# Twelve-row strips, ScalarE moments and an outer bias in a graph layer with gated experts

## The chip, the cores and the metric

The kernel runs on one core of a Trainium2 chip. The metric is the device time of one execution in microseconds. The kernel before takes 369.93 us, the median of three runs (369.87 to 371.19).

## The reference

There are 1250 nodes with 512 features, 40000 edges sorted by `dst`, and two layers. Only the first one is touched:

```
x = x + gnn(layernorm(x)):   h = relu(xn @ W1 + b1) @ W2 + b2          (512 -> 256 -> 512)
                             agg = segment_sum(h[dst], src)            (one row of h per edge)
                             return h + agg
x = x + ffn(layernorm(x)):   gates = softmax(x @ Wg + bg) - 0.25 * sigmoid(x @ Wt + bt), kept where >= 0, normalised
                             sum over 8 experts of gate_e * (x @ We_e + be_e)      (each 512 x 512)
```

`dst` is 1250 times the square of a uniform number, cut to an integer. Low rows therefore have most edges: the first 25 rows have 5657 of them by expectation, the last 25 about 400. The bias vectors are random, not zero.

## The kernel before

**The aggregation as a matrix.** h + agg is (I + A) h, where A counts the edges from row d to column s. A is never multiplied with h but with the hidden layer r = relu(...) of 256 columns, and W2 comes after: (I + A) r W2 + deg b2, where deg is the row sum of I + A. The 1250 nodes are ten tiles of 125.

**Counting.** The edges are 320 chunks of 125. For each window of 25 destination rows DVE compares keys with a table of positions (`compare`, L771): per chunk and edge it writes 384 one-hot numbers in f16, 128 for the place in the window (row x 5 + high part of the source) and 256 for the low part of the source (0 to 249). PE multiplies the two (L1108, 128 x 250 outputs, one matmul per chunk) and sums in PSUM; a first matmul (L1100) enters the node itself. ScalarE takes the 128 x 250 counts to SBUF (`block_out`, L525) and then writes the next position table (`positions`, L493; five tables take turns). SyncE moves the counts to their place in a matrix of 125 rows x 1250 (L368, one DMA of 25 x 5 runs of 250 numbers per window). There are 50 windows, each with a fixed number of chunks per compare (`STEPS`, 16 at the start and 5 at the end), and a loop whose count is read from a table (`wtab`) that is worked out from the keys at the start. Hot buffers hold one-hots for four stages, so DVE runs up to about three windows ahead.

**Hidden layer.** In the first ten slots between windows PE turns x (L1029), multiplies with the centred W1 (`hidden`, L1056) and adds std x b1 with a diagonal matrix (L1058), so that ScalarE's relu with the scale 1/std (`rectified`, L517) gives r. The statistics are BN_STATS on DVE (L736, two tiles at a time, in `first_norm`), the root is on ScalarE (L498), the reciprocal on DVE (L729).

**Aggregation.** Six windows behind the counting PE multiplies r with the moved counts, a tile in six f32 matmuls of 226 to 512 columns, one or two after each window (`aggregate`, L1070). DVE sums the count matrices (`column_sum`, L796); ten small matmuls make deg of it (L1133), DVE adds deg x b2 to x (L854), and ScalarE brings the aggregate to SBUF for W2 (L594, L1146). What follows (second norm, gates, experts) is not touched by the change.

**Order.** It is written by hand on each engine: five instruction streams in `gnn_moe`, joined by semaphores. `win_out` says that a window's counts are in SBUF, `win_moved` that its DMA has landed, `hot_used` that PE has read a hot buffer.

Of the kernel before, what the change touches and what calls it, by code (L numbers as in the profile page):

```python
# [30 lines left out]
def gnn_moe(nc, x, src, dst, W1, b1, W2, b2, Wg, bg, Wt, bt, We, be, out):  # L31
# [12 lines left out]
    WIN = 25  # L44
    HI = 5
    LO = 250
    SW = HI * LO
    WPT = 5
    NW = TILES * WPT
    PART = 4  # L50
    STEPS = ((1, (4, 4, 4, 4)), (2, (3, 3, 3, 3)), (4, (4, 4, 4, 4)), (6, (4, 4, 4)), (9, (4, 3, 3)), (18, (4, 4)),
             (30, (3, 3)), (NW, (3, 2)))
    FIXED = ((1, 2), (2, 1), (NW, 0))
    EARLY = 9
    LAG = 5
    AHEAD = FIXED[0][1] * sum(STEPS[0][1])
    PADS = AHEAD + sum(STEPS[0][1]) - 1
    SEG = 128
    SEGS = 3
    REC = 2 * SEGS  # L60
    HOT = SEGS * SEG
# [4 lines left out]
    assert R * TILES == N and R == WPT * WIN and SW == N and CH * EP == NE  # L66
    assert WIN * HI <= SEG and LO <= 2 * SEG and LO % WIN == 0 and 2 * HI == TILES
    assert D == BANK and ROWS <= 128 and CH <= BANK and KC * SW <= 5 * BANK
    assert (CH + PADS + 1) * REC * WORD < 2 ** 24 and (CH + PADS + 1) * REC < WORD and KC * SW <= 5 * BANK

    with ExitStack() as ctx:
# [36 lines left out]
        self_pos = sb("self_pos", [128, SEG + HI - 1], F16)  # L108
        self_lo = sb("self_lo", [128, 2 * LO - WIN], F16)


        iota_pos = sb("iota_pos", [EP, PART, SEG], I16)
        iota_lo = sb("iota_lo", [EP, 2 * SEG], I16)
        win_base = sb("win_base", [EP, NW])
        places_all = sb("places", [128, WPT * PART * HOT], I16)
        places = [places_all[0:EP, q * PART * HOT:(q + 1) * PART * HOT].rearrange("p (c h) -> p c h", c=PART) for q in range(WPT)]
        base_row = sb("base_row", [ROWS, NW])
        last_row = sb("last_row", [ROWS, NW])
        step_col = sb("step_col", [NW, 1])
        step_inv = sb("step_inv", [NW, 1])  # L120
        first_end = sb("first_end", [NW, 1])
        step_half = sb("step_half", [NW, 1])
# [10 lines left out]
        std_diag = [sb(f"std_diag{i}", [R, R]) for i in range(2)]  # L133
# [20 lines left out]
        below = sb("below", [ROWS, GJ, NW])  # L154
        above = sb("above", [ROWS, GJ, NW])
        hit = sb("hit", [ROWS, GJ, NW])
        hit_idx = sb("hit_idx", [ROWS, 2, GJ, NW])
        wmax = sb("wmax", [NW, 2])
        wtmp = sb("wtmp", [NW, 1])
        wfirst = sb("wfirst", [NW, 1])  # L160
        wcount = sb("wcount", [NW, 1])
        wsteps = sb("wsteps", [NW, 1])
        wcols = sb("wcols", [NW, 3])
        wfirsts = sb("wfirsts", [1, NW])
        wtab = sb("wtab", [1, 2 * NW], I32)
        keys = sb("keys", [EP, (CH + PADS) * REC], I16)
        HOTS = 8
        split = sb("split", [128, HOTS * PART * HOT], F16)
        hot = [split[0:EP, b * PART * HOT:(b + 1) * PART * HOT].rearrange("p (c h) -> p c h", c=PART) for b in range(HOTS)]


        stats1 = sb("stats1", [R, TILES, 6])
        mv1 = sb("mv1", [R, TILES, 2])
        std1 = sb("std1", [R, TILES])
        rstd1 = sb("rstd1", [R, TILES])
        xn = [sb(f"xn{i}", [R, D]) for i in range(2)]
# [5 lines left out]
        counts = [sb(f"counts{i}", [SEG, LO]) for i in range(WPT)]  # L182
        late = sb("late", [128, 4 * SW])
        a_t = [late[0:R, i * SW:(i + 1) * SW] for i in range(3)]
        a_sum = late[0:R, 3 * SW:4 * SW]
        assert KD * N <= 4 * SW
        xt = late[:, 0:KD * N].rearrange("p (k n) -> p k n", k=KD)
        deg1 = sb("deg1", [R, TILES])
# [1123 lines left out]
```

## Time and profile before

| | us |
|---|---|
| median of three runs | 369.93 |
| the profiled execution | 369.96 |
| its span | 368.2 |
| PE, DVE, ScalarE, GpSimd busy | 351.1, 314.0, 127.9, 56.2 |

The counting takes the span from 13.7 to 131 us, the end of the first layer lies from 131 to about 150, and the rest is the second layer. The granted TensorE clock is 1.00 throughout, which is the level of 2.4 GHz. A busy PE is not PE at its peak, and SyncE has no busy time in the table because DMA issues are not counted as busy; their durations stand in the lists of single instructions.

### The profile page before, as it was taken

The page shows a single profiled execution, that of the slowest core. Times are in us where ns is not written, and L with a number is a line of the kernel's source. Part 1 is how long each engine was busy: PE and PEld are TensorE (multiplying, and loading weights), DVE is VectorE, ACT ScalarE, POOL GpSimd, SP SyncE. Part 2 cuts the span into 40 slices and gives each one's busy share as a digit, 9 for nine tenths or more (in the row PEclk, how much of TensorE's full clock was granted, in tenths as well). Part 3 has the DMA queues.
Part 4 walks back from the last instruction along what each step waited for, and adds up shares of the span by engine and source line. Part 5 has one row for each costly group of instructions (what it writes and reads, how often), then busy time and mean ns, then how long its engine had stood idle before and what let it go on. Part 6 is the DMA issues. An engine that isn't in the chain of part 4 may idle for free.

```text
span 368.2 us, 7339 instructions
## 1 busy us (share of the span) xinstructions
PE 351.1 (95%) x2542; PEld 269.7 (73%) x2542; DVE 314.0 (85%) x565; ACT 127.9 (35%) x224; POOL 56.2 (15%) x83
## 2 busy tenths in 40 slices
PE   2999999999999989999999999999999999999995
PEld 1777787656656645457767888888888888888884
DVE  6799997999999878898686888889888888888764
ACT  5844354655679502377731313003030030210000
POOL 7000000000000000063632313050140500500000
PEclk9999999999999999999999999999999999999999
DMA  8971010222222250003000003030030300000133
GB/s 223 214 239 39 16 42 29 74 68 76 79 74 78 84 170 6 0 2 121 3 0 2 0 6 112 0 116 2 1 116 2 114 2 1 2 2 0 44 119 121
DMA packets 16273, 22.06 MB, mean 60 GB/s; under 512 B 2188, under 2 KB 9235, under 8 KB 16236
## 3 DMA queue, kind: packets, MB, share of 16 engines
q1 hardware_dynamic: 15820, 21.05, 19.4%
q10 hardware_dynamic: 416, 0.53, 0.6%
q8 instruction: 21, 0.34, 0.4%
q14 instruction: 16, 0.13, 0.1%
HBM read 12.77 MB, written 2.56 MB: 42 GB/s over the span
## 4 chain that ended last, share of the span: by engine, by line
PE 81%; DVE 10%; issue 3%; DMA 2%; DVEq 2%; ACT 1%; ACTq 0%
PE ps_g L1220 10%; PE ps_g L1221 10%; PE ps_g L1222 10%; PE ps_w L1108 9%; PE ps_g L1070 9%; DVE split L771 3%; PE ps_g L1056 3%; PE ps_a L1220 2%; PE ps_a L1222 2%; PE ps_a L1221 2%; PE ps_w L1221 2%; PE ps_w L1222 2%; PE ps_w L1220 2%; PE ps_g L1146 2%; DVE x_sb L854 2%
## 5 line engine op out<-in xcount | busy, mean ns | idle before, releaser
L771 DVE TENSOR_TENSOR split<-places,keys 125x1536 f16<-125x1536 int16 (+2 forms) x125 | 91.0, 794 | 4.3 <-PE ps_w L1108 1.9
L944 DVE SCALAR_TENSOR_TENSOR x_sb<-ps_g,weight_s,x_sb 125x256 f32<-125x256 f32 (+1 forms) x142 | 75.1, 546 | 19.6 <-PE ps_g L1222 18.4
L1220 PE MATMUL ps_g<-wb_hi,places 128*128 128x256 f16 x212 | 57.8, 273 | 0.1
L1221 PE MATMUL ps_g<-wb_lo,places 128*128 128x256 f16 x212 | 57.8, 273 | 0.0
L1222 PE MATMUL ps_g<-wb_hi,r_sb 128*128 128x256 f16 x212 | 57.8, 273 | 0.0
L1108 PE MATMUL ps_w<-split 125*128 125x250 f16 x402 | 53.7, 270 | 2.4 <-DVE split L771 1.8
L1108 PEld LDWEIGHTS ps_w<-split 125*128 125x128 f16 x402 | 36.7, 97 | 21.0 <-DVE split L771 8.4
L1070 PE MATMUL ps_g<-late,r_sb 125*128 125x512 f32 (+3 forms) x120 | 49.3, 516 | 1.7 <-DMA late<-counts 1.7
L574 ACT ACTIVATE wb_hi<-stage 128x512 f16<-128x512 f32 x7 | 4.4, 628 | 99.1 <-PE ps_g L1222 48.8
L1220 PE MATMUL ps_g<-wb_hi,split 128*128 128x256 f16 x142 | 38.7, 273 | 0.0
L1222 PE MATMUL ps_g<-wb_hi,split 128*128 128x256 f16 x142 | 38.7, 273 | 0.0
L1221 PE MATMUL ps_g<-wb_lo,split 128*128 128x256 f16 x142 | 38.7, 273 | 0.0
L493 ACT ACTIVATE places<-iota_pos,win_base 125x512 int16<-125x512 int16 x50 | 35.7, 714 | 0.0
L525 ACT ACTIVATE counts<-ps_w 128x250 f32<-128x250 f32 x50 | 19.0, 379 | 28.5 <-PE ps_g L1070 23.5
L1070 PEld LDWEIGHTS ps_g<-late,r_sb 125*128 125x128 f32 x120 | 19.5, 191 | 9.7 <-issue 9.0
L1220 PEld LDWEIGHTS ps_g<-wb_hi,places 128*128 128x128 f16 x212 | 20.8, 98 | 3.2 <-DVE x_sb L944 0.6
L442 POOL TENSOR_TENSOR t_sum<-stage 128x512 f32<-128x512 f32 x6 | 7.6, 1273 | 99.5 <-DVE wb_lo L837 87.1
L1221 PEld LDWEIGHTS ps_g<-wb_lo,places 128*128 128x128 f16 x212 | 20.7, 98 | 2.6
L1222 PEld LDWEIGHTS ps_g<-wb_hi,r_sb 128*128 128x128 f16 x212 | 20.7, 98 | 2.4
L944 DVE SCALAR_TENSOR_TENSOR x_sb<-ps_a,weight_s,x_sb 125x256 f32<-125x256 f32 x36 | 17.3, 481 | 4.3 <-PE ps_a L1222 3.7
L1056 PE MATMUL ps_g<-w_sb,x_t 128*125 128x256 f32 x80 | 19.6, 388 | 0.0
L465 POOL MEMSET split<- 128x4 f16 x1 | 0.1, 102 | 124.1 <-ACT counts L525 124.1
(223 smaller groups left out, 665.5 us busy)
## 6 DMA issues: line engine op xcount, KB each, us to landing
stage<-in_L_ffn_W_exp_dram SPq DMA_DIRECT2D x8, 1024.0 KB, 6.0
late<-counts SPq DMA_DIRECT2D x50, 122.1 KB
x_sb<-in_x_dram SPq DMA_DIRECT2D x5, 448.0 KB, 10.3
out_dram<-x_sb SPq DMA_DIRECT2D x10, 224.0 KB
w_sb<-in_L_gnn_W_dram SPq DMA_DIRECT2D x2, 512.0 KB, 10.0
out_dram<-x_sb ACTq DMA_DIRECT2D x10, 26.0 KB
b_sb<-in_L_gnn_b_dram SPq DMA_DIRECT2D x1, 250.0 KB
x_sb<-in_x_dram ACTq DMA_DIRECT2D x1, 208.0 KB
```

What stands on the lines that cost most here:

```text
L442: nc.gpsimd.tensor_tensor(t_sum[:, T1 - T1, :, :], b12, b11, ALU.subtract).then_inc(t_added, 1)
L493: nc.scalar.activation(places[w % WPT][:, :, 0:SEG], iota_pos[:, :, :], ACT.Identity, bias=win_base[:, w:w + 1], scale=1.0).then_inc(pos_r ...
L525: nc.scalar.activation(counts[q][:, :], ps_w[w % 2][:, 0:LO], ACT.Copy).then_inc(win_out, 1)
L771: nc.vector.tensor_tensor(hot[hot_at(w, p)][:, 0:n, :].rearrange("p c (k x j) -> p (c k) x j", k=SEGS, j=2), places[w % WPT][:, 0:n, :].re ...
L854: nc.vector.scalar_tensor_tensor(out=x_sb[:, i, :], in0=b2_sb[:, :], scalar=deg1[:, i:i + 1], in1=x_sb[:, i, :], op0=ALU.mult, op1=ALU.add ...
L944: nc.vector.scalar_tensor_tensor(out=x_sb[:, i, a:z], in0=bank[0:R, at:at + z - a], scalar=weight_s[:, expert_of(u), i:i + 1], in1=x_sb[:, ...
L1056: nc.tensor.matmul(r_bank[i % 2], x_t[i % XTS][:, k, :], w1_sb[:, k, :], start=(k == 0), stop=False)
L1070: g = nc.tensor.matmul(ps_g[:, a:z], r_sb[:, i, c * 128:(c + 1) * 128], a_t[i % 3][:, a - c * SW:z - c * SW], start=opens, stop=False, ski ...
L1108: mm = nc.tensor.matmul(bank[:, 0:LO], hot[hot_at(w, p)][:, c, 0:SEG], hot[hot_at(w, p)][:, c, SEG:SEG + LO], start=False, stop=False, ski ...
L1220: nc.tensor.matmul(out_cols, hi_x, wb_hi[par][:, q, k, :], start=(opens and k == 0), stop=False, skip_group_check=True)
L1221: nc.tensor.matmul(out_cols, hi_x, wb_lo[par][:, q, k, :], start=False, stop=False, skip_group_check=True)
L1222: mm = nc.tensor.matmul(out_cols, lo_x, wb_hi[par][:, q, k, :], start=False, stop=(k == 1), skip_group_check=True)
```

## The change

- **Strips.** Windows of 12 rows (`WIN`), taken two at a time as a group, 54 groups (the first two and the last have one strip). Place in the strip is row x 10 + high part, the low part has 125 values; a chunk is 2 x 126 one-hot numbers, its matmul gives 128 x 125. Both strips of a group go to one PSUM bank of 250 columns and are evicted by one ScalarE instruction. Each strip is moved by a DMA of its own, 12 x 10 runs of 125 numbers; one that straddles two tiles by two.
- **Table.** One table of 12606 ascending numbers replaces the five position tables; a strip reads its own piece of it. ScalarE writes it in 18 pieces of up to 700.
- **Start.** The arithmetic for the loops' table now runs on one partition, row-wise, after PE has turned the ends of the strips.
- **Norm.** The first norm's statistics go to ScalarE: a copy that sums, a square that sums, a root, for each tile (`moments`).
- **b1.** relu(z + b1) is max(z, -b1) + b1. PE's diagonal matmul goes; ScalarE scales z, DVE takes the maximum with -b1 in two instructions of five tiles (`raise_to_bias`), and since (I + A) times a constant row is deg times it, b1 W2 is added to b2 once, by two matmuls and one DVE add.

```diff
-    WIN = 25
-    HI = 5
-    LO = 250
+    WIN = 12
+    HI = 10
+    LO = 125
...
+    NG = 54
+    RINGS = 5
     LAG = 5
+    SUM_LAG = 7
+    FIXED = ((1, 2, (6, 6)), (2, 1, (4, 4)))
+    LOOP = ((1, (5, 5), 0), (2, (4, 4), 0), (3, (6,), 11), (4, (5,), 9), (5, (4,), 7), (10, (6,), 5), (13, (5,), 4),
+            (30, (4,), 3), (NG - 1, (3,), 2), (NG, (2,), 0))
...
+            for g in range(NG):
+                q = g % RINGS
+                sp.wait_ge(win_out, g + 1)
+                for s, a, z, tile, at in MOVES[g]:
+                    if tile > begun:
+                        begun = tile
+                        sp.wait_ge(g_done, tile - 2)
+                        sp.wait_ge(a_summed, max(tile - 3, 1))
+                    sp.dma_start(a_t[tile % 3][at:at + z - a, :].rearrange("p (h l) -> p h l", h=HI),
+                                 counts[q][SHIFT + a * HI:SHIFT + z * HI, s * LO:(s + 1) * LO]).then_inc(win_moved[q], 16)
...
+            def moments(i):
+                act.wait_ge(x_in[i // 2], 16)
+                act.wait_ge(x_rest[min(i // 2, 1)], 16)
+                nc.scalar.activation(moment_out[:, :], x_sb[:, i, :], ACT.Copy, scale=-1.0 / D,
+                                     accum_out=minus_mean1[:, i:i + 1]).then_inc(ln1_mean, 1)
+                act.wait_ge(ln1_mean, i + 1)
+                nc.scalar.activation(moment_out[:, :], x_sb[:, i, :], ACT.Square, bias=minus_mean1[:, i:i + 1], scale=1.0,
+                                     accum_out=squares1[:, i:i + 1]).then_inc(ln1_squares, 1)
+                act.wait_ge(ln1_squares, i + 1)
+                nc.scalar.activation(std1[:, i:i + 1], squares1[:, i:i + 1], ACT.Sqrt, bias=eps[0:R, :], scale=1.0 / D).then_inc(ln1_std, 1)
...
+            def block_out(g):
+                q = g % RINGS
+                if g >= RINGS:
+                    act.wait_ge(win_moved[q], MOVED[g - RINGS])
+                act.wait_ge(win_done, g + 1)
+                cols = LO * len(windows_of(g))
+                nc.scalar.activation(counts[q][:, 0:cols], ps_w[g % 2][:, 0:cols], ACT.Copy).then_inc(win_out, 1)
...
             for k in range(SLOTS):
+                if k + MOMENTS_AHEAD < TILES:
+                    moments(k + MOMENTS_AHEAD)
                 if k > 0:
                     rectified(k - 1)
                 if k + XTS < TILES:
...
                 if k in LAST_SLOT:
                     block_out(LAST_SLOT[k])
...
             def rstd(j):
+                dve.wait_ge(ln1_std, 2 * j + 2)
                 nc.vector.reciprocal(rstd1[:, 2 * j:2 * j + 2], std1[:, 2 * j:2 * j + 2]).then_inc(ln1_rstd, 1)
...
+                        if p == 0:
+                            dve.wait_ge(hot_used, dve.snap(need_reg))
+                        nc.vector.tensor_tensor(hot[hot_at(stage, p)][:, 0:n, :].rearrange("p c (k x j) -> p c k x j", k=SEGS, j=2),
+                                                places_of(windows[s], n),
+                                                keys[:, ds(key_at, n * REC)].rearrange("p (c k j) -> p c k j", k=SEGS, j=2).unsqueeze(3)
+                                                .broadcast_to([EP, n, SEGS, SEG // 2, 2]),
                                                 ALU.is_equal).then_inc(hot_ready[p], 1)
...
+            def raise_to_bias(half):
+                a, z = half * TILES // 2, (half + 1) * TILES // 2
+                dve.wait_ge(b1_ready, 1 + KC)
+                dve.wait_ge(r_scaled, TILES)
+                nc.vector.tensor_tensor(r_sb[:, a:z, :], r_sb[:, a:z, :], b1_all[:, :].unsqueeze(1).broadcast_to([R, z - a, C]),
+                                        ALU.max).then_inc(r_ready, 1)
...
             aggregate(TILES - 1, 0, 2)
+            pe.wait_ge(w2_in, 16)
+            pe.wait_ge(b1_ready, 1 + KC)
+            pe.wait_ge(win_out, NG)
+            for c in range(KC):
+                b = nc.tensor.matmul(ps_w[1][0:R, :], b1_wide[:, c, :], w2_sb[:, c, :], start=(c == 0), stop=(c == KC - 1))
+            b.then_inc(b2_done, 1)
             pe.wait_ge(a_summed, TILES - 1)
```

SyncE's queue before, in the counting phase; `late` is the count matrix, `counts` the evicted windows:

```order
14 L368 DMA late<-counts 25x5x250 [waits win_out] x15
15 L368 DMA late<-counts 25x5x250 [waits a_summed,g_done,win_out]
16 L368 DMA late<-counts 25x5x250 [waits win_out] x4
17 L368 DMA late<-counts 25x5x250 [waits a_summed,g_done,win_out]
18 L368 DMA late<-counts 25x5x250 [waits win_out] x4
```

The same place now, groups 4 to 7; group 6 ends tile 0 and starts tile 1:

```order
19 L426 DMA late<-counts 12x10x125 [waits win_out]
20 L426 DMA late<-counts 12x10x125
21 L426 DMA late<-counts 12x10x125 [waits win_out]
22 L426 DMA late<-counts 12x10x125
23 L426 DMA late<-counts 5x10x125 [waits win_out]
24 L426 DMA late<-counts 7x10x125
25 L426 DMA late<-counts 12x10x125
26 L426 DMA late<-counts 12x10x125 [waits win_out]
27 L426 DMA late<-counts 12x10x125
```

Fifty issues became 114: two for a wait on `win_out`, and three where a strip lies in two tiles.

PE's queue before, at the end of the first layer; the last two aggregation pieces ahead of the degree matmuls (L1133):

```order
402 L1070 MATMUL ps_g<-late,r_sb 128x452
403 L1070 MATMUL ps_g<-late,r_sb 128x512 x2
404 L1133 MATMUL ps_a<-ones,late 125x1 x10
405 L1070 MATMUL ps_g<-late,r_sb 128x226
406 L1070 MATMUL ps_g<-late,r_sb 128x286
```

The same place now:

```order
428 L1130 MATMUL ps_g<-late,r_sb 128x452
429 L1130 MATMUL ps_g<-late,r_sb 128x512 x2
430 L1218 MATMUL ps_w<-w_sb,b_wide 125x512 x2
431 L1222 MATMUL ps_a<-ones,late 125x1 x10
432 L1130 MATMUL ps_g<-late,r_sb 128x226
```

The two matmuls of b1 with W2 stand between the aggregation pieces that need the last DMA and the degree matmuls.

## Rows read from the trace of the kernel before

**Rows 1.** Busy time by stretch of the span: us, then engine, busy us (instructions).
```profile
61.00:131.00 70.00, 68.67 (x408) 43.60 (x407) 66.65 (x93) 44.30 (x86) 0.00 (x0) 1.00 0.26 75
```
**Rows 2.** Chain of waits, 44 to 101 us: start, us, what.
```profile
45.22 0.43 PE ps_g L1058 x2
...
92.50 0.11 PE ps_w L1100
92.61 0.64 PE ps_w L1108 x6
93.25 0.86 PE ps_g L1070 x2
...
100.65 0.43 PE ps_w L1108 x4
...
163.37 0.23 PE ps_g L1168 x4
```
**Rows 3.** Chain of waits, 131 to 143 us.
```profile
131.97 5.90 DMA late<-counts
138.10 1.96 PE ps_g L1070 x4
140.06 2.09 PE ps_a L1133 x20
```
**Rows 4.** Groups by shape: xcount, busy us, mean ns, idle before and releaser.
```profile
L1108 PE MATMUL ps_w<-split 125*128 125x250 f16 x402 | 53.7, 270 | 2.4 <-DVE split L771 1.8 <-issue 0.2
L771 DVE TENSOR_TENSOR split<-places,keys 125x1536 f16<-125x1536 int16 x47 | 41.8, 951 | 3.4 <-PE ps_w L1108 1.9 <-ACT places L488 1.1 <-issue 0.3
L771 DVE TENSOR_TENSOR split<-places,keys 125x1152 f16<-125x1152 int16 x58 | 41.0, 751 | 0.9 <-issue 0.7
L771 DVE TENSOR_TENSOR split<-places,keys 125x768 f16<-125x768 int16 x20 | 11.0, 550 | 0.0
L493 ACT ACTIVATE places<-iota_pos,win_base 125x512 int16<-125x512 int16 x50 | 35.7, 714 | 0.0
L796 DVE TENSOR_TENSOR late<-late 125x1250 f32<-125x1250 f32 x9 | 13.1, 1456 | 3.5 <-DMA late<-counts 3.5
L736 DVE BATCH_NORM_STATS2 stats<-x_sb 125x6 f32<-125x512 f32 x10 | 6.4, 680 | 0.0
```
**Rows 5.** DVE's timeline, two places: start, us, instructions merged.
```profile
24.90 3.56 DVE L771 TENSOR_TENSOR split<-places,keys 125x1536 f16<-125x1536 int16 x4
...
86.13 6.77 DVE L771 TENSOR_TENSOR split<-places,keys 125x1152 f16<-125x1152 int16 x10
```
**Rows 6.** SyncE's issues by line (ns min/median/max), and the first two in the timeline.
```profile
L368 SPq DMA_DIRECT2D late<-counts x50: 742/742/931, 32.9 to 132.0; - x50
L383 SPq DMA_DIRECT2D out_dram<-x_sb x10: 317/317/359, 347.3 to 364.9; - x10
L349 SPq DMA_DIRECT2D stage<-in_L_ffn_W_exp_dram x8: 367/385/1865, 19.3 to 289.4; - x8
0.74 0.38 SPq L339 DMA_DIRECT2D dst_i<-in_dst_dram  x1
1.18 0.41 SPq L340 DMA_DIRECT2D src_i<-in_src_dram  x1
```
**Rows 7.** Timeline of the start: first hit operation and first compare.
```profile
4.61 0.36 DVE L665 TENSOR_TENSOR above<-last_row,cmin 80x200 f32<-80x200 f32 x1
...
13.68 3.56 DVE L771 TENSOR_TENSOR split<-places,keys 125x1536 f16<-125x1536 int16 x4 [1.09 <-ACT places L488]
```
**Rows 8.** ScalarE groups by shape that resemble the moments, and the eviction.
```profile
L525 ACT ACTIVATE counts<-ps_w 128x250 f32<-128x250 f32 x50 | 19.0, 379 | 28.5 <-PE ps_g L1070 23.5 <-PE ps_w L1123 4.4
L574 ACT ACTIVATE wb_hi<-stage 128x512 f16<-128x512 f32 x7 | 4.4, 628 | 99.1 <-PE ps_g L1222 48.8 <-PE ps_w L1222 20.2 <-PE ps_a L1222 20.2
L498 ACT ACTIVATE std<-mv,eps 125x2 f32<-125x2 f32 x5 | 1.5, 291 | 0.4 <-DVE mv L739 0.4
```
**Rows 9.** DMA issues: KB each, us from issue to landing.
```profile
dst_i<-in_dst_dram SPq DMA_DIRECT2D x1, 156.2 KB, 2.5
```

More of the change, by code:

```diff
@@ L181, in gnn_moe @@
         r_sb = r_all[0:R, :].rearrange("p (t c) -> p t c", t=TILES)
-        counts = [sb(f"counts{i}", [SEG, LO]) for i in range(WPT)]
+        counts = [sb(f"counts{i}", [128, 2 * LO]) for i in range(RINGS)]
         late = sb("late", [128, 4 * SW])
@@ L185, in gnn_moe @@
         a_sum = late[0:R, 3 * SW:4 * SW]
+        below, above, hit = (late[0:ROWS, k * GJ * NV:(k + 1) * GJ * NV].rearrange("p (j v) -> p j v", j=GJ) for k in range(3))
+        hit_idx = late[0:ROWS, 3 * GJ * NV:5 * GJ * NV].rearrange("p (a j v) -> p a j v", a=2, j=GJ)
         assert KD * N <= 4 * SW
@@ L317, in moved @@
         def moved(eng, tile):
-            for q in range(WPT):
-                eng.wait_ge(win_moved[q], 16 * (tile + 1))
+            for q in range(RINGS):
+                eng.wait_ge(win_moved[q], MOVED_BY[tile][q])
         PRODUCT, READ = {}, {}
@@ L547, in _ @@
-            positions(3)
-            low_places(4)
-            positions(4)
+            for i in range(MOMENTS_AHEAD):
+                moments(i)
             turned(2)
@@ new lines, in compare, with one_step @@
+                dve.wait_ge(places_ready, 1 + table_part(g))
+                if g == 0:
+                    dve.wait_ge(pads_ready, 2)
+                windows = windows_of(g)
+                def one_step(stage, parts, k, ahead):
+                    for p, (s, n) in enumerate(parts):
+                        key_at = nc.s_assert_within(
+                            k + (s * behind_of(g) + sum(m for r, m in parts[:p] if r == s) - ahead) * REC, 0, (CHUNKS - n) * REC,
+                            skip_runtime_bounds_check_because="the table's steps begin at or behind a group's first chunk, the pads hold the rest")
+                        if p == 0:
[4 more added lines that the diff above has]
+                                                .broadcast_to([EP, n, SEGS, SEG // 2, 2]),
@@ L1120, in _ @@
-            for w in range(NW):
-                count(w)
-                if w < WPT + LAG:
-                    nc.tensor.matmul(ps_w[w % 2][:, 0:2], zeros[0:1, 0:128], zeros[0:1, 0:2], start=False, stop=True,
+                stage = stage_of(g)
+                steps, parts = fixed_of(g)
+                for f in range(steps):
+                    one_step(stage, parts)
+                    stage = stage + 1
+                    next_slot()
+                with pe.Fori(0, pe.value_load(wtab[0:1, NG + g:NG + g + 1])):
+                    one_step(stage, loop_of(g))
@@ new lines, in _ @@
+            pe.wait_ge(self_ready, 4)
+            begins = [LAST[i] + LAG for i in range(TILES)]
+            pieces = {}
+            for i in range(TILES - 1):
+                for n in range(len(cuts)):
+                    pieces.setdefault(begins[i] + min(n, 4), []).append((i, n))
+            for g in range(NG):
+                count(g)
+                if g not in pieces:
+                    nc.tensor.matmul(ps_w[g % 2][:, 0:2], zeros[0:1, 0:128], zeros[0:1, 0:2], start=False, stop=True,
```

535 lines of the change are left out of this document (268 added, 267 removed).

## The prediction

> **What bounds the kernel now.** I read the profile in this order: busy time by stretch, the chain of waits, the groups of instructions by shape, then the engine timelines and SyncE's issues. The stretches [rows 1] show the counting phase (61 to 131 us): PE is busy for 68.7 of 70 us and DVE for 66.7. Two engines are near their limit, so taking work from one alone yields little. The chain [rows 2] says that PE decides by a hair there: each window is one 0.11 us entry matmul (L1100), its chunk matmuls at 0.107 us each (0.64 us for 6), and a piece of the aggregation; from 92.61 to 100.65 one tile of five windows took 8.04 us. Before about 42 us DVE decides, with compares and the first norm's statistics. The phase ends with a DMA [rows 3]: the last window's counts leave ScalarE at 131.95, land 5.90 us later, PE aggregates (1.96 us), counts degrees (from 140.06), and DVE's x updates follow. So the profile's question for the change is: when does the last counts DMA land, and what then stands before the degree matmuls?
>
> **Amounts.** The chunk tables can be worked out from the fixed inputs. Old: 402 chunks in 125 compares, which the rows confirm (47, 58 and 20 compares, 402 matmuls) [rows 4]. New, by the same arithmetic: 476 chunks in 119 compares (18 of 6 chunks, 12 of 5, 42 of 4, 46 of 3, one of 2), 54 entry matmuls plus 9 where a group straddles two tiles. Chunks shrink from 384 to 252 elements on DVE and from 250 to 125 columns on PE.
>
> **DVE.** Compares of 1536, 1152 and 768 elements take 951, 751 and 550 ns, 0.52 ns per element [rows 4]; started one behind the other, four of 1536 take 3.56 us and ten of 1152 take 6.77 [rows 5], a pitch of about 0.067 us + 0.522 ns per element. Old: 47 x 0.87 + 58 x 0.67 + 20 x 0.47 = 89.0 us. New: 18 x 0.86 + 12 x 0.725 + 42 x 0.593 + 46 x 0.462 + 0.33 = 70.6 us. The statistics (ten at 680 ns, plus aggregates) take 8 us more away [rows 4]; the two maxima over 1280 f32 add 2 x 1.5 = 3.0 us by the 1456 ns of 1250 elements [rows 4]. DVE gains 23 us.
>
> **PE.** Four gate matmuls (L1168, 9 columns) take 0.23 us, 57 ns each [rows 2]; that is the lower bound for a chunk matmul of 125 columns, the 107 ns of 250 columns the upper. I take 57, since 125 columns at 250's pace are 53: 476 x 0.057 = 27 us against 43. The ten b1 matmuls (a pair of pieces takes 0.43 in the chain [rows 2], 4.3 us) go, entries add about 1. PE gains 19 us. By the Trainium skill ("TensorE: Matmul & The Clock Gate", section Back-to-back issue gap) a stream of weight load and 128-column matmul pairs runs at about 81 ns, which the 57 ns row does not contradict for such columns; by it PE would have 11 us more, still below what follows.
>
> **SyncE, which nothing in the busy table shows.** Each counts DMA takes SyncE 742 ns to issue (minimum and median), while output stores take 317 and expert loads 385 at the median [rows 6]. Back to back, issues stand 0.04 to 0.06 us apart (1.18 - 0.74 - 0.38, for one) [rows 6]. Today 50 issues in 99 us cost nothing. The change makes 114 of them: two per group of two strips, three where a group straddles a tile [SyncE's ordered rows in the section on the change]. At 0.785 us a group needs 1.57 us, a tile of 5.2 groups 11.4 x 0.785 = 8.95 us. DVE needs per tile 5.2 x 2 x 0.593 + 1.38 = 7.5 us (4-chunk strips) or 6.2 (3-chunk), PE 5.2 x (0.11 + 6 x 0.057) + 4.2 + 0.1 = 6.7 (4.2 is 2500 columns at 0.86 per 512 [rows 2]). SyncE is thus the slowest engine, just over the old 8.04 us per tile. What the issue costs in its new shape (12 x 10 runs of 125 elements for 25 x 5 of 250) no row shows. The rows bound it by 0.317 (the cheapest store) and, if what 742 ns has beyond that grows with the pieces in a row (10 now, 5 before: 0.317 + 2 x 0.425), by 1.17. I take 0.742, the nearest row: same memories, same partition reshape, 120 pieces for 125. The Trainium skill ("DMA: Bandwidth & Descriptors", section Why a DMA increments its semaphore by 16 and not by 1) says that a DMA spreads over the largest number up to 16 that divides both outer counts: 5 engines for 25 and 125, 12 for 12 and 120. The rows don't show the spread. By it the flight would be shorter; should the issue be paid by the engine, it would come to 0.317 + 12 x 0.085 = 1.34 us.
>
> **When SyncE saturates.** The first compare stood at 13.68 [rows 7]. The strips more than double the width of the five hit operations (360 ns at 200 elements [rows 7], 432 now, +0.24 us each), the key transposes follow them, and the row arithmetic is now eight dependent steps behind PE's row matmuls where three stood (about 0.2 us each): first compare at about 16.4, +2.7. From there to group 11's compare DVE does 27 us of compares, the w1 centring 1.14, four weight sums 2.4, one maximum 1.5, loop heads and reciprocals 2.5, and two waits on ScalarE. ScalarE's moments are new there: copy 0.63 + square 0.72 + root 0.29 with their gaps make 1.75 us a tile by the nearest instructions (628, 714 and 291 ns [rows 4, 8]), and with transposes, scalings and evictions between them the tenth ends at about 39, where DVE stands at about 36 waiting for the last reciprocal; with the wait for the eighth that is 3.6 us. Group 11 is compared by 55.0, and behind its matmuls, the first aggregation piece (0.86 [rows 2]) and the eviction (0.38 [rows 8]) SyncE gets it at 56.6. From then on 93 issues x 0.785 = 73.0 us follow without a hole: DVE offers a group every 1.2 to 1.5 us, five count buffers let it run ahead. SyncE ends at 129.6.
>
> **The end.** From issue end to landing I take 2.0 us (dst: 2.5 us with its 0.38 us issue [rows 6, 9]), against 5.16 in the old end [rows 3], where the expert load issued right behind shared the queue; the last move is now two rows. Landing 131.6. PE: 0.24 + 1.96 as before, then the new b1 W2, two f32 matmuls of 512 columns, four pieces like the 0.86 us pair [rows 2] = 1.75 us, placed ahead of the degree matmuls on PE, where nothing covers it: the DMA wait lies before it in the same queue. Degrees start at 135.5 instead of 140.06. DVE's bias add (0.69) lies under their 2.1 us. Everything behind is the old code: -4.5 us. The profiled execution took 369.96 us around its 368.2 span (median of three 369.93), so 363.7 + 1.8 = **365.5 us**. With the old landing of 5.16 it would be 368.6; its own range is 362 to 369. ScalarE's 25 us less (50 position writes at 714 ns [rows 4] for 18 table pieces) is worth nothing: it idles 26 of 70 us already [rows 1].
>
> **Rivals.**
> *SyncE does not bind (0.22).* For: 317 and 385 ns for larger transfers [rows 6]; the new shape has 10 runs an engine. Against: 742 without scatter. At 0.55 us an issue, a tile needs 6.3 us; DVE leads to group 29 (82.6), then PE with 24 groups x 0.45 + 18.9 = 29.7 us: 112.3, landing 115.7, and with DVE's 7 us of weight splits in front of the last column sum the degrees start at 120. -20 us: 350 us. By the skill's 81 ns it would be about 358.
> *The issue grows with the pieces (0.16), slower.* Place: the same SyncE issues. For: 742 against 317 is not explained by bytes, since the store is larger. Against: expert loads have four pieces in a row and 385. Degrees start at the old 140.06 when landing is at 136.1, SyncE's end at 134.1, so 77.5 / 93 = 0.83 us per issue pitch is where it turns slower. At 1.0 it gives 365.5 + 93 x 0.215 = 385.5 us, at 1.17 + 0.04 it gives 405.
> *The compare loses its pace (0.03), slower.* Its read gets one more step (12 x 63 pairs from two places). At the 1.16 ns per element of the f32 add [rows 4], 70.6 becomes about 140 us, and with 25 us of other work behind 16.4 DVE ends at 181, 51 us behind SyncE: 417 us.
> *No change in effect (0.07).* SyncE as forecast, but early phase or flight 3 us worse: 368 to 372 us.
>
> **Numbers.** The forecast has 0.52. Faster by over 0.5% (below 368.1): 0.22 + 0.47 = 0.69. Within 0.5% (what a measurement can't tell from no change): 0.09. Slower: 0.16 + 0.03 + 0.03 = 0.22. The range takes in the cheap case down to 349 and the forecast with a pitch of 0.87 us up to 374, and leaves out the dear issues and a lost compare pace, under 0.2.
>
> **What would show it.** Right: SyncE's issue line near 742 ns x114, count moves back to back from about 57 us, ScalarE's evictions waiting for the moves, PE and DVE both with 10 us more idle between 60 and 130 than now, a landing near 132, four b1 W2 pieces before the degrees. Wrong: an issue below 0.6 us with PE full again (350), above 0.83 (slower), chunk matmuls at 107 ns, or compares of 1008 elements over 0.7 us. If DVE's wait for the roots is not seen between 33 and 40 us, the moments were mis-sized.

## The result: 2.6% slower, and the profile after

The changed kernel takes 379.56 us (median of four runs, 377.73 to 382.52) against 370.06 us for the kernel before on the same chip: a ratio of 1.026, with a 95% interval from 1.0185 to 1.033. The forecast was 365.5 us. The profiled execution took 380.37 us with a span of 378.6; it was 369.96 and 368.2 before.

Busy time by stretch comes first: us, then for each engine busy us and instructions, then the granted TensorE clock, the DMA share and GB/s. The first fence is the changed kernel, the second the kernel before, cut at the same places.

```profile
13.70:61.00 47.30, 40.29 (x325) 32.38 (x324) 32.23 (x51) 32.53 (x87) 0.00 (x0) 1.00 0.37 101
61.00:81.50 20.50, 18.85 (x131) 11.32 (x132) 20.50 (x31) 10.69 (x21) 0.00 (x0) 0.92 0.25 62
81.50:131.00 49.50, 44.77 (x294) 25.96 (x293) 36.65 (x64) 16.12 (x34) 0.00 (x0) 0.93 0.27 69
```
```profile
13.70:61.00 47.30, 45.45 (x289) 36.10 (x289) 45.98 (x73) 22.62 (x52) 0.00 (x0) 1.00 0.31 90
61.00:81.50 20.50, 20.27 (x137) 13.54 (x136) 19.16 (x24) 11.22 (x23) 0.00 (x0) 1.00 0.23 65
81.50:131.00 49.50, 48.40 (x273) 30.06 (x272) 47.49 (x70) 33.08 (x64) 0.00 (x0) 1.00 0.27 79
```
VectorE (the third engine in a row, behind PE and its weight loads) is busy for 13.8 us less up to 61 us, where it waits (below), and for 10.8 us less from 81.5 on. Counted up to the start of the degree matmuls in each kernel, it is busy for 98.9 us where it was 119.6: the work did shrink. The time did not: from 81.5 us on neither PE nor VectorE is full, and the clock, 1.00 before, is 0.93. Something outside the busy table sets the pace.

SyncE's issues (ns minimum, median and maximum) answer to [rows 6], and two groups by shape to [rows 4]:
```profile
L426 SPq DMA_DIRECT2D late<-counts x114: 653/772/977, 30.1 to 141.5; - x114
```
```profile
L808 DVE TENSOR_TENSOR split<-places,keys 125x1008 f16<-125x1008 int16 x42 | 25.7, 687 | 2.0 <-PE ps_w L1181 2.0
L1181 PE MATMUL ps_w<-split 125*128 125x125 f16 x476 | 38.5, 222 | 7.9 <-DVE split L808 7.0 <-issue 0.4
```
The counts are those forecast, 114 moves, 119 compares in all and 476 chunk matmuls. (The mean of 222 ns is the length of one in the pipeline; in the chain of waits six take 0.33 us.) One issue takes 772 ns at the median where the old shape took 742. From group 11's first move, at 66.0 us, to the last, at 141.54, there are 92 steps in 75.5 us, 0.82 us each. The view of waits gives SyncE 9.3 us in 17 waits there, 16 of them for copies, but the trace's single issues leave no room for so much: these 93 issues take 71.4 us together and 4.8 us lie between them, 0.04 to 0.06 us behind most, about 0.1 behind seven and 0.5 once. SyncE is full from 66 us on.

The end of the counting phase, in the chain of waits (start, us, what), answers to [rows 3]:
```profile
139.91 0.77 SPq L426
...
140.73 0.77 SPq L426
...
141.54 1.91 DMA late<-counts
...
143.80 2.41 PE ps_g L1130 x4
146.21 2.96 PE ps_w L1218 x4
149.16 2.08 PE ps_a L1222 x20
```
SyncE is on the chain with issues 0.82 us apart (139.91 and 140.73). The last move, whose issue starts at 141.54, lands at 143.45, PE aggregates, computes b1 W2 (L1218), and the degree matmuls start at 149.16, 9.1 us later than the 140.06 of before. Behind that point 229.4 us follow, 228.1 before. The start of the degrees therefore accounts for 9.1 of the 10.4 us by which the span grew, and I read every experiment by it.

VectorE's timeline of the start (start, us, instructions merged; idle before and releaser in brackets) answers to [rows 5, 7]:
```profile
16.50 1.80 DVE L808 TENSOR_TENSOR split<-places,keys 125x1512 f16<-125x1512 int16 x2 [1.70 <-issue]
...
23.84 2.97 DVE L808 TENSOR_TENSOR split<-places,keys 125x1008 f16<-125x1008 int16 x4
35.76 1.80 DVE L808 TENSOR_TENSOR split<-places,keys 125x1512 f16<-125x1512 int16 x2 [8.95 <-PE ps_w L1181]
...
61.27 4.17 DVE L808 TENSOR_TENSOR split<-places,keys 125x1260 f16<-125x1260 int16 x6
65.35 1.49 DVE L865 TENSOR_TENSOR r_sb<-r_sb,b_all 125x1280 f32<-125x1280 f32 x1
66.75 6.03 DVE L808 TENSOR_TENSOR split<-places,keys 125x1008 f16<-125x1008 int16 x10
72.69 1.47 DVE L842 TENSOR_TENSOR late<-late 125x1250 f32<-125x1250 f32 x1
```
The first compare stands at 16.50 (16.4 forecast), ten compares of 1008 elements take 6.03 us (5.93 forecast). But VectorE fills all one-hot buffers by 26.8 us and then waits 8.95 us for PE to read one. PE goes through its queue in order, and the hidden tiles and transposes stand ahead of the chunk matmuls. Twice more it waits 2.31 and 1.98 us for the same reason. The chain of waits lies on ScalarE from 14.16 to 26.31 us, on the moments and the copies of x between them, before PE's hidden tile at 26.82 takes over. But PE's own waits for ScalarE are short up to 61 us, 0.5 us for the copies and 0.6 for r, and without the moments (a_bn_dve, below) group 1 is copied at 35.10 us for 35.37: PE's work itself fills this time. From 61 to 81.5 us VectorE is then the full engine; the two maxima of 1.49 us (at 59.87 and 65.35) and two column sums of 1.47 stand among its compares.

### The profile page after: what moved, and what is told of

Same layout as the page of the kernel before. It is cut to its first block, busy times and chain, and to the rows that moved or that the text cites. A ratio compares the mean times of both kernels' runs of the same rounds, so it can differ in the third digit from the quotient of the medians.

```text
span 378.6 us, 7563 instructions
## 1 busy us (share of the span) xinstructions
PE 347.1 (92%) x2613; PEld 262.2 (69%) x2613; DVE 295.6 (78%) x571; ACT 120.2 (32%) x231; POOL 54.6 (14%) x102
## 4 chain that ended last, share of the span: by engine, by line
PE 81%; ACT 4%; DVE 4%; issue 4%; SPq 2%; DMA 2%; DVEq 2%; ACTq 0%
PE ps_g L1130 12%; PE ps_g L1309 10%; PE ps_g L1311 10%; PE ps_g L1310 10%; PE ps_w L1181 5%; PE ps_g L1233 3%; PE ps_g L1115 3%; SPq L426 2%; PE ps_a L1309 2%; PE ps_a L1311 2%; PE ps_a L1310 2%; PE ps_w L1311 2%; PE ps_w L1310 2%; PE ps_w L1309 2%; DMA late<-counts 2%
## 5 line engine op out<-in xcount | busy, mean ns | idle before, releaser
L808 DVE TENSOR_TENSOR split<-places,keys 125x756 f16<-125x756 int16 (+4 forms) x119 | 73.2, 682 | 17.1 <-PE ps_w L1181 15.1
L1130 PE MATMUL ps_g<-late,r_sb 125*128 125x512 f32 (+3 forms) x120 | 57.6, 587 | 9.9 <-DMA late<-counts 6.6
L1181 PEld LDWEIGHTS ps_w<-split 125*128 125x128 f16 x476 | 30.8, 100 | 22.9 <-DVE split L808 14.0
L1181 PE MATMUL ps_w<-split 125*128 125x125 f16 x476 | 38.5, 222 | 7.9 <-DVE split L808 7.0
L562 ACT ACTIVATE counts<-ps_w 128x250 f32<-128x250 f32 (+1 forms) x54 | 20.1, 373 | 53.7 <-PE ps_g L1130 44.0
L1130 PEld LDWEIGHTS ps_g<-late,r_sb 125*128 125x128 f32 x120 | 20.7, 203 | 17.9 <-issue 17.6
L842 DVE TENSOR_TENSOR late<-late 125x1250 f32<-125x1250 f32 x9 | 13.2, 1462 | 16.7 <-DMA late<-counts 16.0
```

The lines of the kernel that those rows point to most:

```text
L562: nc.scalar.activation(counts[q][:, 0:cols], ps_w[g % 2][:, 0:cols], ACT.Copy).then_inc(win_out, 1)
L808: nc.vector.tensor_tensor(hot[hot_at(stage, p)][:, 0:n, :].rearrange("p c (k x j) -> p c k x j", k=SEGS, j=2), places_of(windows[s], n), k ...
L842: nc.vector.tensor_tensor(a_sum, a_t[0] if i == 1 else a_sum, a_t[i % 3], ALU.add).then_inc(a_summed, 1)
L1130: g = nc.tensor.matmul(ps_g[:, a:z], r_sb[:, i, c * 128:(c + 1) * 128], a_t[i % 3][:, a - c * SW:z - c * SW], start=opens, stop=False, ski ...
L1181: mm = nc.tensor.matmul(bank[:, s * LO:(s + 1) * LO], one_hots[:, c, HOT - 128:HOT], one_hots[:, c, 0:LO], start=False, stop=False, skip_g ...
```

## The experiments

Theory A: SyncE's queue of issues sets the end of the counting phase. Rivals: the early phase (ScalarE's moments), the transfers themselves, b1 W2 and its maxima. All "groups" are pairs of strips, numbered from 0. Each kernel was compared with the kernel before on the same chip. "Degrees" is the start of the degree matmuls in the profiled execution.

| kernel | what | median us | ratio to before, 95% | degrees |
|---|---|---|---|---|
| before | | 370 | | 140.06 |
| changed | | 379.56 | 1.0185 to 1.033 | 149.16 |
| b_three_moves | 150 issues in place of 50 | 400.08 | 1.077 to 1.0917 | 168.72 |
| a_actq | ScalarE issues the second strip | 375.84 | 1.0104 to 1.0242 | 145.40 |
| a_actq_b1first | and b1 W2 earlier | 377.59 | 1.0112 to 1.0265 | 148.13 |
| a_poolq | GpSimd issues the second strip | 368.75 | 0.9932 to 0.9995 | 136.56 |
| b_poolq | before, GpSimd issues 20 of 50 | 369.94 | 0.9955 to 1.002 | 141.05 |
| a_bn_dve | statistics back on VectorE | 381.35 | 1.025 to 1.0345 | 151.10 |
| b_moments | before, moments on ScalarE | 377.07 | 1.0154 to 1.023 | 149.97 |
| b_bias_first | before, outer b1 | 373.04 | 1.0061 to 1.014 | 140.93 |
| b_moments_bias_first | before, both | 374.86 | 1.0082 to 1.0205 | 142.90 |
| a_b1first | b1 W2 earlier | 377.16 | 1.0179 to 1.0273 | 145.94 |
| a_poolq_b1first | two queues, b1 W2 earlier | 366.64 | 0.986 to 0.994 | 135.70 |
| a_poolq_bn | and statistics on VectorE | 366.94 | 0.9896 to 0.9956 | 135.67 |
| a_poolq_late_max | and the second maximum later | 366.76 | 0.9868 to 0.9943 | 135.65 |
| b_last_split | before, last move in two | 369.26 | 0.9972 to 1.0011 | 138.95 |
| b_load_held | before, expert load held back | 369.78 | 0.9977 to 1.0014 | 138.81 |

**b_three_moves.** Does an issue cost the same whatever it carries?
```diff
-sp.dma_start(a_t[...][q * WIN:(q + 1) * WIN, :]..., counts[q][0:WIN * HI, :])
+for a, z in ((0, 9), (9, 17), (17, WIN)):
+    sp.dma_start(a_t[...][q * WIN + a:q * WIN + z, :]..., counts[q][a * HI:z * HI, :])
```


> The kernel before with one edit: each of its 50 moves is three DMAs of 9, 8 and 8 rows instead of one of 25, the same bytes in 150 issues. Theory A, an issue costs SyncE 0.74 to 0.81 us whatever its size: 40 groups from about 60 us on need 2.3 us each where they come every 1.8, the queue saturates, the last landing moves from 132 to 146 to 152 us, and the kernel takes 382 to 390 us. Rival, an issue's time goes with its rows and pieces (a third each, 0.25 to 0.3 us): SyncE is busy 40 us as before, and the time stays within 1 us of 370.

Its issue line and the end of its chain:
```profile
L369 SPq DMA_DIRECT2D late<-counts x150: 668/690/953, 34.1 to 162.3; - x150
...
160.74 0.78 SPq L369
161.56 0.69 SPq L369
162.29 2.44 DMA late<-counts
```
A third of the rows costs 690 ns instead of 742. On SyncE the issue is nearly a fixed price, and the same bytes in 150 issues move the last landing to 164.7 us and add 8.4% to the time. My estimate let 40 windows start at about 60 us where window 10 was copied at 68.9, so 400 us came where 382 to 390 was written; the rival is out by far.

**a_actq and a_actq_b1first.** From group 11 on the second strip's moves go through another engine's queue.
```diff
+def by_act(g, s): return g >= 11 and s == 1
 for g in range(..., NG):
     block_out(g)
+    act_moves(g)      # waits for win_out, then act.dma_start of the second strip
```


> The changed kernel with one edit: from group 11 on the moves of each group's second strip are issued from ScalarE's queue, right behind its copy of the group, and SyncE keeps the first strip's. Theory A, SyncE's queue of issues binds the counting phase (93 issues of 0.77 us, back to back at a pitch of 0.81 us from 61 us on): its share falls to about 50 issues, 38 us, it no longer binds, and the phase is left to VectorE's comparisons; 12 to 20 us less, 360 to 367 us, PE's clock without its gaps. Theory B, the phase is late because of its first part (ScalarE's moments, VectorE's loop turns) and the SyncE queue only follows: within 2 us of 379.6. Theory C, the transfers themselves (pieces of 500 B) are slow: no gain either, and the landing comes more than 2.5 us behind the last issue.

> The kernel of a_actq, and the four matmuls b1 W2 stand ahead of the last tile's first aggregation instead of behind it, that is in PE's wait for the last move. Theory A, they are on the path between the last landing and the degrees (2.96 us at half clock in the changed kernel, 1.75 at full): 1.7 to 3 us less than a_actq. Rival: they wait for ScalarE's last copy (the bank they write), which ends about when the last move is issued, 2 us before the landing, so that most but not all is hidden: at least 1.2 us less. If nothing comes of it, the degrees wait for VectorE's last column sum instead.

Only 3.7 us came, with intervals that overlap those of the changed kernel (the degrees start 3.8 us earlier). ScalarE's timeline in a_actq shows what the other queue costs:
```profile
69.56 0.36 ACT L568 ACTIVATE counts<-ps_w 128x250 f32<-128x250 f32 x1
69.95 0.78 ACTq L643 DMA_DIRECT2D late<-counts  x1
70.78 0.88 ACT L572 ACTIVATE places<-places,piece_base 128x700 int16<-128x700 int16 x1 [0.86 <-ACT counts L568]
71.57 0.36 ACT L568 ACTIVATE counts<-ps_w 128x250 f32<-128x250 f32 x1
```
ScalarE copies one group (0.36), issues (0.78) and writes a piece of the table (0.88) before its next copy: 2.0 us for most groups from 65 to 84 us, while every group needs that copy. By group 20 the copies are 4.7 us late (83.94 for 79.24). From there the last 33 groups take 55.0 us, where the changed kernel takes 58.2. What follows: ScalarE's queue isn't free. The result speaks against B and C, which had no gain, but not beyond noise, and A is not yet shown. a_actq_b1first was a miss as well: moving b1 W2 brought nothing measurable (377.59 for 375.84 us). In its profiled execution PE had its earlier aggregation pieces up to b1 W2, and no wait to fill.

**a_poolq.** The same moves on GpSimd, with semaphores of their own, and, as the control, 20 moves of the kernel before.
```diff
+for g in range(NG):
+    pool.wait_ge(win_out, g + 1)
+    pool.dma_start(...)      # second strip, g >= 11, counted on pool_moved[q]
```


> The changed kernel with one edit: from group 11 on the moves of the second strip are issued by GpSimd, which has nothing else to do in the counting phase, instead of by SyncE. Theory A2, two limits in a row: with SyncE alone the groups come every 1.74 us (21 to 53 in the changed kernel), with ScalarE's help every 1.67 us, there PE's chain has 13 us of 54 in waits for ScalarE, which is issuing. With an idle engine issuing, these waits go, too: 1.4 to 1.5 us a group, the last landing near 133 us where the changed kernel had 143, and 367 to 371 us for the kernel. Rival D, GpSimd's issue is dearer than SyncE's (over 1.4 us for one) and binds in its turn: 376 us or more. Rival E, the chain of copies and comparisons, not the issue, sets the 1.67 us: 374 to 377, as with ScalarE's queue.

> A control: the kernel before with 20 of its 50 moves issued by GpSimd. Theory A: one issue of 0.74 us in a window of 1.59 us does not bind SyncE there, so nothing changes, within 1 us of 370. Rival, a second queue helps by itself (shorter flights, less queueing): 2 us or more less, and a_poolq's gain would say nothing of the strips' issues.

GpSimd's issue line, SyncE's wait for copies from 60 to 143 us, two of the stretches, and the end of the chain, all of a_poolq:
```profile
L536 POOL DMA_DIRECT2D late<-counts x46: 572/572/737, 66.3 to 129.3; - x46
```
```profile
SPq L440 <- ACT counts L592: 26.6, 33, 1.8
```
```profile
61.00:81.50 20.50, 18.99 (x133) 11.37 (x134) 20.50 (x31) 10.71 (x21) 6.48 (x11) 0.92 0.31 75
81.50:131.00 49.50, 47.09 (x322) 27.91 (x321) 41.68 (x69) 17.21 (x38) 20.39 (x39) 1.00 0.37 80
```
```profile
130.04 2.24 DMA late<-counts
...
132.88 1.95 PE ps_g L1160 x4
134.84 1.72 PE ps_w L1248 x4
136.56 2.09 PE ps_a L1252 x20
```
This decides it. 46 moves on an idle engine take 10.8 us off the kernel (379.56 to 368.75), and the landing comes 11.2 us earlier. SyncE now waits 26.6 us for copies; between its single issues from 66 us on lie 28.1 us, where the changed kernel has 4.8. The first 21 groups are copied at the same times in both kernels (the last of them at 79.2 and 79.1 us). From there on, 33 groups take 58.2 us with SyncE alone and 50.6 us with two queues, and the backlog of issues behind the last copy (4 us) is gone as well. PE's clock from 81.5 us on is 1.00 again. The control moved by nothing measurable, so a second queue is worth something only where the first one is full. With both queues the result is that of A2 (367 to 371 us); D and E are out.

**a_bn_dve, b_moments.** What the moments cost, by taking them out of the changed kernel and by putting them alone into the kernel before.
```diff
-moments(i)            # ScalarE: Copy and Square with accum_out, Sqrt
+nc.vector.bn_stats(...); nc.vector.bn_aggr(...)      # a_bn_dve; b_moments is the reverse
```


> The changed kernel with one edit: the first norm's statistics are again BN_STATS and BN_AGGR on VectorE (as in the kernel before), ScalarE takes only the roots. Theory A, SyncE's queue binds from 61 us on, behind a first part that ScalarE's moments (1.8 us a tile, from 14 us on) held up: without them the groups up to 10 are counted earlier, the queue fills earlier and ends as much earlier; VectorE gets about 9 us of statistics back. Net 0 to 3 us less, 376 to 380. Theory B, the moments are what made the change slow: 5 to 10 us less. Rival, VectorE is the bound of the first part: the statistics add up to 9 us, 385 to 389.

> The kernel before with one part of the change alone: the first norm's moments by two ScalarE activations with accumulation a tile, none on VectorE. Theory M, ScalarE (0.72, 0.82 and the root, 1.8 us a tile from 14 us on) takes the place of VectorE's statistics (9 us) as what the first hidden tiles wait for, while PE is busy 45 of the 47 us up to 61 anyway: 369 to 373 us. Rival, VectorE's 9 us come off: 362 to 366. Rival, ScalarE's evictions get late behind the moments: over 374.

a_bn_dve was a miss: 381.35 us where A had 376 to 380, with an interval that overlaps that of the changed kernel. Theory B and its 5 to 10 us are out. Without the moments VectorE waits 6.5 us for PE up to 61 us instead of 13.2, but its own statistics and aggregates take 7.9. Group 11 is copied at 67.11 us for 65.56, and the degrees start 1.9 us later: the late start of the full queue reaches the end. b_moments was a miss, too: 7 us slower, a size that only its rival had, and the rival named late evictions as the cause. ScalarE's first tile and PE's timeline show why:
```profile
20.00 0.62 ACT L512 ACTIVATE moment_out<-x_sb 125x512 f16<-125x512 f32 x1
20.52 0.20 ACT L512 ACTIVATION_READ_ACCUMULATOR moment_out<-x_sb 125x1 f32 x1
20.75 0.72 ACT L515 ACTIVATE moment_out<-x_sb,minus_mean 125x512 f16<-125x512 f32 x1
21.38 0.18 ACT L515 ACTIVATION_READ_ACCUMULATOR moment_out<-x_sb,minus_mean 125x1 f32 x1
21.60 0.29 ACT L518 ACTIVATE std<-squares,eps 125x1 f32<-125x1 f32 x1
```
```profile
30.33 1.22 PE L1071 MATMUL ps_g<-b_all,std_diag 125*125 125x256 f32 x2 [6.59 <-ACT std_diag L507]
```
A tile takes 1.8 us on ScalarE, and with the kernel before's diagonal matmul PE cannot close a hidden tile without the diagonal of its deviation. It stands 6.59 us for it, and the first window is evicted at 43.7 instead of 32.5 us. With the outer b1 PE needs no deviation any more.

**b_bias_first, b_moments_bias_first.** The outer b1 alone, and both parts without the strips.
```diff
-nc.tensor.matmul(r_bank[i % 2], std_diag[i % 2], b1_all, start=False, stop=True)
+nc.vector.tensor_tensor(r_sb[:, a:z, :], r_sb[:, a:z, :], b1_all[...], ALU.max)   # -b1, two halves
+b = nc.tensor.matmul(ps_w[1][0:R, :], b1_wide[:, c, :], w2_sb[:, c, :], ...)      # ahead of the last tile
```


> The kernel before with the second part alone: b1 as a maximum with its negative and degree times b1 W2 (whose four matmuls stand ahead of the last tile's aggregation, in PE's wait for the last move). It takes 20 fp32 matmuls of 0.43 us, 8.6 us, from PE while PE is the busiest engine, adds two maxima of 1.5 us to VectorE. Theory: 4 to 8 us of PE's gain arrive, 362 to 366 us. Rival, VectorE (busy 46 of 47 us up to 61) keeps its pace and takes 3 us more: 370 to 374 us.

> The kernel before with both parts and its own strips of 25 rows: everything of the change but the strips, with b1 W2 in PE's last wait. Theory: PE is 8.6 us and VectorE 6 us less loaded up to 61 us, SyncE still issues 50 moves: 360 to 366 us, which puts the loss of the changed kernel on the strips. Rival, ScalarE's moments set the pace of the early groups: 369 to 374 us.

Both miss their theory; the rivals with 370 to 374 and 369 to 374 us come closest. What leaves PE's queue is 4.3 us and not the 8.6 expected (a pair of pieces takes 0.43 us in the chain [rows 2], and there are ten pairs), and this gain doesn't arrive. The window before the first maximum is out 2.4 us earlier than in the kernel before (60.7 for 63.1), and two maxima of 1.49 us with a wait for b1's copies turn that into 0.9 us late (68.7 for 67.8), because VectorE is as full as PE there. At the end b1 W2 adds its 1.72 us to PE, which works without a pause from 131.67 us on. Both parts together cost 1.4%, so the strips are not all of the loss. Putting the moments in costs the degrees 2.0 us with the outer b1 and 9.9 us without.

**a_b1first, a_poolq_b1first.** b1 W2 into PE's last wait.
```diff
-aggregate(TILES - 1, 0, 2)
 for c in range(KC): b = nc.tensor.matmul(ps_w[1][0:R, :], b1_wide[:, c, :], w2_sb[:, c, :], ...)
+aggregate(TILES - 1, 0, 2)
```


> The changed kernel with b1 W2 ahead of the last tile's first aggregation. In it PE waits for the last landing (143.45 us) much longer than in the kernels with two queues, where the move up brought no more than 1 us. Theory: the four matmuls, 2.96 us at half clock where they stand, fit into the wait, and PE has worked just before the landing: 2.5 to 3.5 us less than 379.6. Rival: the matmuls wait for ScalarE's last copy and end close to the landing, under 1 us.

> a_poolq (368.75 us) with the four matmuls b1 W2 ahead of the last tile's first aggregation. There PE waits 2.24 us for the last landing, and they take 1.72. Theory: they leave the path to the degrees; 1 to 1.8 us less, 367 to 367.8 us. Rival: what follows waits for something else (VectorE's last column sum), no gain, 368.5 to 369.

In the changed kernel the landing stays (143.64), and what follows shrinks:
```profile
141.71 1.93 DMA late<-counts
...
143.98 1.96 PE ps_g L1130 x4
145.94 2.08 PE ps_a L1222 x20
```
The degrees start 3.2 us earlier, and the aggregation is back at full clock (1.96 for 2.41). The median is 2.4 us lower, just under the 2.5 to 3.5 expected, with intervals that overlap. With two queues the start moves by 0.86 us; the intervals of the two medians (366.64 and 368.75) touch.

**a_poolq_bn, a_poolq_late_max.** On top of a_poolq_b1first, statistics back on VectorE, or the maximum of tiles 5 to 9 behind group 28 instead of 13.
```diff
-RAISE_AT = {10: 0, 13: 1}
+RAISE_AT = {10: 0, 28: 1}
```


> a_poolq_b1first with the first norm's statistics back on VectorE (BN). Is the move of the moments to ScalarE worth anything here, where the queue no longer hides it? In the kernel before the moments alone cost 7 us; in the changed kernel BN in their place cost 1.8 us. Theory: group 11 is evicted 1.5 us later, as in a_bn_dve, and VectorE, busy through 61 to 80 us, passes that on: 1 to 2.5 us more than a_poolq_b1first. Rival, the moments bind the first part and BN frees it: 2 us less.

> a_poolq_b1first with the second maximum (1.49 us on VectorE, for tiles 5 to 9) behind the comparison of group 28 instead of 13. Theory: VectorE is the bound from 61 to 80 us (19.0 of 19.0 us busy) and not from 100 us on (16.6 of 20), so the maximum costs up to 1.5 us where it stands and nothing where it goes: 0.5 to 1.5 us less. Rival, PE takes up the difference later: within 0.3 us.

Neither moved the time: the degrees start at 135.67 and 135.65 for 135.70. My expectations, 1 to 2.5 us more and 0.5 to 1.5 us less, were both wrong. PE takes up what VectorE gains or loses before the end.

**b_last_split, b_load_held.** Why the last move flew 5.9 us (from the copy's end) in the kernel before.
```diff
+for a, z in ((0, 16), (16, WIN)) if w == NW - 1 else ((0, WIN),):      # b_last_split
+for q in range(WPT): sp.wait_ge(win_moved[q], 16 * TILES)              # b_load_held, ahead of load_expert(2)
```


> The kernel before with its last move alone cut in two, 16 and 9 rows. Theory L, that move's flight of 5.2 us behind its issue (2.0 in the changed kernel) comes from its shape (25 rows over few DMA engines): the larger half takes 16 of 25 of it, and the landing comes about 1 us later issued but 1.5 to 2 us sooner landed: 1 to 2 us less, 368 to 369. Rival H, it comes from the expert load issued 0.3 us behind it, which shares the DMA engines: nothing gained, 370 to 371.

> The kernel before with the expert load that is issued right behind the last move held back until all moves have landed. Rival H: the move then flies 2 us instead of 5.2, the degrees start 3 us earlier, 366 to 368 us unless the load, 5 us later, is missed. Theory L: the flight stays at 5 us and the time at 370.

The time changed in neither. The chain of each no longer holds the DMA; this is b_load_held, and SyncE's issues there:
```profile
131.27 7.54 PE ps_g L1072 x20
138.81 2.08 PE ps_a L1135 x20
```
```profile
129.68 3.70 SPq L368 DMA_DIRECT2D late<-counts  x3
136.77 0.39 SPq L349 DMA_DIRECT2D stage<-in_L_ffn_W_exp_dram  x1
```
PE works through the pieces of tile 8 without a pause and goes straight on into tile 9. A shorter flight gains at most 1.2 us in the kernel before, by either means, because PE's own backlog ends just below it. The traces do tell L from H, in part. In b_load_held the last issue starts at 132.64 us and SyncE's waits for all moves, behind which the load stands, end at 136.3: 3.6 us of flight where the kernel before has 5.9. The load behind it thus made 2.3 us of it, as H has it in kind. In b_last_split both pieces have landed by 136.4, under 3 us behind the start of the second issue (133.48) and in spite of the load, so that the shape counts, too. In the changed kernel the load is still issued right behind the last move, at 142.26, and that move of two rows lands in 1.91 us.

## Why the prediction was wrong, step by step

- **Amounts, compares, chunk matmuls: right.** 119 compares, for 1008 elements at 0.603 us a step (0.593), chunk matmuls at 55 ns (57), 114 moves. The moments were sized right, too: 1.8 us a tile (1.75), the tenth done at 37.4 us (39). The Trainium skill ("TensorE: Matmul & The Clock Gate", section Back-to-back issue gap) has about 81 ns for a pair of weight load and 128-column matmul; the trace shows less, so its 11 us don't arise.
- **SyncE is the slowest engine: right**, and shown by a_poolq and b_three_moves. The price was 0.772 for 0.742 us: from the first start to the last end 76.2 us for 73.0, +3.2 us. By the spread rule of the Trainium skill ("DMA: Bandwidth & Descriptors", section Why a DMA increments its semaphore by 16 and not by 1) an issue paid by the DMA engine would have come to 1.34 us; the measured 0.772 speaks against such a payment. The spread itself the traces bear out: the kernel before's last move of 25 rows raised its semaphore six times, once at the start and five times between 135.4 and 137.9 us, and the two 12-row moves of group 52 in the changed kernel raised theirs 26 times, thirteen for each. The pitch of 0.82 us from one issue to the next stayed below the 0.83 at which the rival on dear issues turned slower, so it is not what made the kernel slower by itself.
- **When it saturates: the step that failed.** The prediction had group 11 at SyncE by 56.6 us, its first move stands at 66.0, +9.4 us. It gave VectorE "two waits on ScalarE" of 3.6 us, for the roots. These waits are not there between 33 and 40 us. VectorE waited 13.2 us in three places, and for PE, which reads one-hots in the order of its queue, behind hidden tiles and transposes; the forecast had no wait for PE in this part. VectorE ended group 11's compares at 62.8 us (55.0; the terms as written add up to 54.5), so that its other work must have come out about 2 us cheaper than forecast. The first aggregation behind them ran at half clock, 2.04 us for 0.86. Once SyncE was full, this late start reached the end whole, and a_bn_dve shows the link: 1.5 us later at group 11, 1.9 us later at the degrees. No run made the first part shorter, so what an earlier start would have given back is not shown. With two queues most of the delay was made good.
- **Flight: too long by 0.8 us.** The forecast's 2.0 us count from the end of the issue. The 1.91 of the chain count from its start; from its end, at 142.21, it is 1.24. The gain over the old flight was credited as if PE had been waiting for it alone, but the two last kernels show that in the kernel before a short flight starts the degrees only 1.2 us earlier. The load that stood behind the old last move, and that the prediction names for its long flight, stands behind the new one, too.
- **Behind the landing: the clock.** 0.35 + 2.41 + 2.96 where I had 0.24 + 1.96 + 1.75, +1.8 us. PE had waited 4.00 us for the last move, and from 145.2 to 148.5 us its granted clock was 0.50. I had every term at full clock. Four pieces of b1 W2 took 2.96 us here and 1.72 in a_poolq. Another 1.3 us lie behind the degrees.
- **The sum.** 9.4 + 3.2 - 0.8 + 1.8 + 1.3 = 14.9 us, the difference between the 363.7 forecast for the span and 378.6.
- **What was not in it: the parts' worth.** The forecast took 19 us from PE and 23 from VectorE. Up to the degrees PE is busy for 111.1 us in a_poolq where it was 121.5 in the kernel before, so 10 us less, and VectorE for 99.0 where it was 119.6. That brings 3.5 us even without SyncE's limit (a_poolq, degrees at 136.56; that this is close to the 135.5 forecast is luck, as the forecast had SyncE full). In the kernel before, the moments alone cost 7 us and the outer b1 alone costs 3.

## What to carry to other kernels

Count DMA issues as an engine's work. Finer tiles multiply a fixed price per issue, and a queue that never shows as busy sets the end; a second, idle queue gave back 10.8 us here and nothing where the first queue had room. Test parts apart and together: the moments cost 7 us beside a matmul that needs their root, and nothing measurable beside the form that doesn't, once the queue was relieved. When an engine will be full from some point on, the thing to get right is when that point comes, through every in-order queue ahead of it. The version with two queues and b1 W2 in PE's wait, 366.64 us, beats both kernels: 0.990 of the kernel before, interval 0.986 to 0.994.

## What the runs showed of the hardware

- Issuing a reshaping DMA between two on-chip buffers took SyncE 742 ns for 25 rows, 772 ns for 12 rows in 120 runs of 500 B, and 690 ns for 8 or 9 rows. For 12 rows it took 782 ns on ScalarE's queue and 572 on GpSimd's; GpSimd took 766 ns for 25 rows (b_poolq), so that there the price went with the shape.
- On GpSimd's queue such a move of 12 rows landed 2.8 us behind the start of its issue at the median. The last move, of two rows on SyncE, took 1.91 us in the changed kernel and 2.24 in a_poolq.
- A 25-row move landed 5.9 us behind the start of its issue with a load of 1 MB issued right behind it, and 3.6 us with that load held back.
- Chunk matmuls of 125 columns went at 55 ns each in a stream, weight loads included.
- The granted clock was at the lower of its two levels, 1.2 GHz, in five stretches of the changed kernel up to 170 us, where the kernel before had none. They start at 63.2 us (PE had waited 1.23 us for VectorE), 100.7 (2.62 us for a DMA), 117.9 (1.59 us), 145.2 (4.00 us for the last move) and 152.0 (PE without a pause since 143.80). Around the second of them PE's timeline reads:
```profile
96.24 0.50 PE L1181 MATMUL ps_w<-split 125*128 125x125 f16 x6
99.36 1.10 PE L1130 MATMUL ps_g<-late,r_sb 125*128 125x512 f32 x2 [2.62 <-DMA late<-counts]
...
100.73 1.96 PE L1130 MATMUL ps_g<-late,r_sb 125*128 125x512 f32 x2
```
  A pair of pieces takes 1.10 us right behind the wait and 1.96 us in the next group, at the lower level. Four of the five stretches follow a wait of PE, the last doesn't, and no run here changed the waits alone, so that the waits as the cause are not shown.
